# Third layer of an eight-layer transformer kernel: row additions, score maxima and the next layer's routing moved to earlier places between the steps

## What was changed

It touches only where the pieces stand. The additions of batch 2's gathered rows and its norm's statistics go from unit (2,1) into (2,0), those of batch 3 to earlier steps of (2,1). The fronts and queries of batches 2 and 3 stand two steps earlier in (2,1) and (2,2). Of the maxima for unit (2,2), M0 goes from step 7 to step 6; of those for (2,3), M0 and M1 go from step 7 to steps 5 and 6. M3 and MT in (2,0) go from steps 5 and 7 to 3 and 6. Layer 3's stats, norms and fronts of batches 0 and 1 stand wholly in (2,2), and its routing of the first half one step earlier in (2,3). The output projections of the unit before, with their additions (the last two numbers of EPILOGUE), go to earlier steps. On GpSimd four more gathers stand ahead of batch 2's norm and the last six behind it, and the preparation of layer 3's tables follows batch 3's norm.

```diff
 LATE_PLACES = {
-    (2, 0): [((0, 0, 0), "M0", 2, 1), ((1, 1, 0), "M1", 2, 1), ((2, 2, 0), "M2", 2, 1), ((5, 5, 2), "M3", 2, 1),
-             ((7, 5, 7), "MT", 2, 1), ((0, 4.5, 0), "combine0", 1, 2)],
-    (2, 1): [((0, 0.4, 0), "combine1", 1, 2), ((0, 0.6, 0), "stats", 2, 2),
-             ((0, 0.8, 0), "norm", 2, 2), ((4, 0, 4), "front", 2, 2), ((5, 5.5, 5), "Q", 2, 2), ((0, 6.6, 0), "combine0", 1, 3),
-             ((7, 7, 7), "M0", 2, 2), ((7, 7, 7), "M1", 2, 2), ((7, 7, 7), "M2", 2, 2), ((7, 7, 7), "M3", 2, 2),
-             ((7, 7, 7), "MT", 2, 2), ((0, 7.5, 0), "combine1", 1, 3), ((0, 7.5, 0), "stats", 2, 3)],
-    (2, 2): [((0, 0, 0), "norm", 2, 3), ((2, 0, 2), "front", 2, 3),
-             ((3, 3, 3), "Q", 2, 3), ((7, 7, 6), "M0", 2, 3), ((7, 7, 6), "M1", 2, 3), ((7, 7, 7), "M2", 2, 3),
-             ((7, 7, 7), "M3", 2, 3), ((7, 7, 7), "MT", 2, 3)],
+    (2, 0): [((0, 0, 0), "M0", 2, 1), ((1, 1, 0), "M1", 2, 1), ((2, 2, 0), "M2", 2, 1), ((3, 3, 0), "M3", 2, 1),
+             ((6, 3.1, 6), "MT", 2, 1), ((0, 4.5, 0), "combine0", 1, 2), ((0, 4.6, 0), "combine1", 1, 2),
+             ((0, 4.7, 0), "stats", 2, 2)],
+    (2, 1): [((0, 0.1, 0), "norm", 2, 2), ((2, 0, 2), "front", 2, 2), ((3, 3, 3), "Q", 2, 2), ((0, 3.5, 0), "combine0", 1, 3),
+             ((0, 4.5, 0), "combine1", 1, 3), ((0, 4.6, 0), "stats", 2, 3),
+             ((6, 6, 0), "M0", 2, 2), ((0, 6.1, 0), "norm", 2, 3), ((7, 7, 7), "M1", 2, 2), ((7, 7, 7), "M2", 2, 2),
+             ((7, 7, 7), "M3", 2, 2), ((7, 7, 7), "MT", 2, 2)],
+    (2, 2): [((0, 0, 0), "front", 2, 3), ((1, 2, 1), "Q", 2, 3), ((5, 5, 0), "M0", 2, 3), ((6, 6, 0), "M1", 2, 3),
+             ((7, 7, 7), "M2", 2, 3), ((7, 7, 7), "M3", 2, 3), ((7, 7, 7), "MT", 2, 3)],
 }
 SORTED_PLACES = {
-    2: {("stats", 0): (0, 3.2, 0), ("norm", 0): (0, 3.4, 0), ("front", 0): (5, 0, 5), ("stats", 1): (0, 6.1, 0)},
-    3: {("norm", 1): (0, 0.1, 0), ("front", 1): (1, 0, 1), ("R", 0): (2, 2, 3),
-        ("rank", 0): (3, 0, 0), ("slots", 0): (0, 3, 0), ("stats", 2): (0, 5.2, 0)},
+    2: {("stats", 0): (0, 2.2, 0), ("norm", 0): (0, 3.1, 0), ("stats", 1): (0, 3.2, 0), ("front", 0): (4, 0, 4),
+        ("norm", 1): (0, 5.1, 0), ("front", 1): (6.2, 0, 6.2)},
+    3: {("R", 0): (1, 1, 1), ("rank", 0): (2, 0, 0), ("slots", 0): (0, 2, 0), ("stats", 2): (0, 4.2, 0)},
 }
-EPILOGUE = {0: (3.5, 7, 7), (0, 3): (0.2, 3, 3), 2: (3.5, 5, 6), (2, 1): (0.9, 6, 6), (2, 2): (1.5, 5, 6), (2, 3): (0.5, 5, 5),
+EPILOGUE = {0: (3.5, 7, 7), (0, 3): (0.2, 3, 3), 2: (3.5, 5, 6), (2, 1): (0.9, 4, 4), (2, 2): (0.5, 3, 3), (2, 3): (0.5, 4, 4),
             6: (3.5, 7, 7), 7: (3.5, 8, 8)}
...
                 if (which, L, b) == ("in", 2, 2):
                     routed_gather(2, range(0, 16))
-                    routed_gather(3, range(0, 6))
-                if (which, L, b) == ("in", 2, 3):
-                    routed_gather(3, range(6, 16))
+                    routed_gather(3, range(0, 10))
+                if (which, L, b) == ("in", 3, 0):
                     for x in range(4, 8):
                         pool.wait_ge(s_rga[x], 16 * 2 * TOPK)
                     sorted_tables()
...
                 pool.tensor_tensor(rstd[:, n % 2, :], vare[:, n % 2, :], mhalf[:, :], ALU.pow).then_inc(s_rstd, 1)
+                if (which, L, b) == ("in", 2, 2):
+                    routed_gather(3, range(10, 16))
                 if which == "in" and LAYERS[L] == ATTN:
```

## The computation

```python
x = x + _L0_ffn_ref(_layernorm(x), ...)                       # layer 1: 16 experts, 4 chosen for each row
x = x + _L1_xcond_ref(_layernorm(x), ctx, ctx, tau, ...)      # layer 2: attention, 16 heads of 8, 77 keys
x = x + _L1_ffn_ref(_layernorm(x), ...)                       # layer 3: 8 experts, 1 chosen for each row

# attention, for each batch b of 512 rows
scores = (einsum('bhqd,bhkd->bhqk', q, k) * tau + delta) / sqrt(8)
p_attn = softmax(scores, axis=-1)
x = einsum('bhqk,bhkd->bhqd', p_attn, v)
return x @ Wo.T + bo
```

## Baseline

| what | value |
| --- | --- |
| median of 3 runs | 1086.56 us (1082.09 to 1086.96) |
| the profiled execution's own time | 1087.89 us |
| its span in the trace | 1085.8 us |
| its mean granted TensorE clock | 0.818 |
| TensorE busy with matmuls | 758.3 us (70%) |
| VectorE busy | 633.7 us (58%) |
| ScalarE busy | 338.9 us (31%) |
| GpSimd busy | 278.4 us (26%) |
| the 192 reductions of the maxima | 473 ns each, 83.4 us |
| the 96 exponentials | 1017 ns each, 95.7 us |

### Profiler output for the unedited kernel

One profiled execution on the slowest core, in us unless ns is written; L12 is line 12 of the kernel. 1 busy time (PEld: TensorE's weight loads), 2 busy tenths in 40 slices (PEclk: granted clock), 3 DMA queues, 4 the chain that ended last, 5 costly groups with the idle time before them and its releaser, 6 DMA issues. The chain is left out here.

```text
span 1085.8 us, 13412 instructions
## 1 busy us (share of the span) xinstructions
PE 758.3 (70%) x3916; PEld 474.7 (44%) x3916; DVE 633.7 (58%) x2049; ACT 338.9 (31%) x572; POOL 278.4 (26%) x331
## 2 busy tenths in 40 slices
PE   2587762759667647667656738275788688779998
PEld 1123332759566313223545624174565333335554
DVE  6657745335133626755343463887877757667764
ACT  3454420535233226224202111001232356531231
POOL 4140466320515353402133222631011100000000
PEclk9989865869868669667788856676998899889999
DMA  6144022334432330260121100000201111000000
GB/s 162 42 129 170 27 80 84 108 103 112 130 96 67 98 94 15 54 221 24 44 78 44 40 7 1 0 30 36 71 1 44 44 44 45 0 1 11 10 11 11
DMA packets 70784, 64.87 MB, mean 60 GB/s; under 512 B 9076, under 2 KB 62637, under 8 KB 70202
## 3 DMA queue, kind: packets, MB, share of 16 engines
q1 hardware_dynamic: 53178, 47.36, 15.1%
q0 software_dynamic: 5120, 10.50, 3.3%
q10 hardware_dynamic: 12416, 6.16, 1.9%
HBM read 34.94 MB, written 22.54 MB: 53 GB/s over the span
## 5 line engine op out<-in xcount | busy, mean ns | idle before, releaser
L2492 POOL TENSOR_SCALAR s_vare<-s_mv 128x4 f32<-128x4 f32 x40 | 9.2, 230 | 465.9 <-DVE s_mv L1214 465.9
L1309 DVE TENSOR_REDUCE s_nmx<-psum_all 128x4 f32<-128x308 f32 x192 | 83.4, 473 | 57.6 <-PE psum_all L652 34.5
L2065 ACT ACTIVATE s_hT<-psum_all 77x1024 f32<-77x1024 f32 x96 | 95.7, 1017 | 64.8 <-PE psum_all L673 46.4
L652 PE MATMUL psum_all<-s_ks,s_t 128*128 128x308 bf16 x192 | 60.5, 360 | 51.7 <-DVE s_nmx L1309 24.1
L671 PE MATMUL psum_all<-s_t,s_ks 128*77 128x512 bf16 x192 | 84.4, 439 | 10.5 <-ACT s_hT L2065 7.6
L673 PE MATMUL psum_all<-s_t,s_ks 128*77 128x512 bf16 x192 | 82.8, 431 | 0.0
L1570 DVE COPY s_t<-s_arena 128x256 f32 x94 | 21.3, 290 | 102.2 <-remote 49.0
L2398 POOL DMA_INDIRECT s_w<-routed_y,s_cT x64 | 62.0, 968 | 73.1 <-issue 72.4
L900 PE MATMUL psum_all<-s_arena,s_hT 128*128 x376 | 62.2, 301 | 20.9 <-issue 19.5
L2384 POOL DMA_INDIRECT routed_x<-s_x_normed,s_cT x64 | 63.2, 988 | 48.9 <-DVE s_cT L1509 29.4
L693 PE MATMUL psum_all<-s_hT,s_v 77*32 77x512 f32 x384 | 59.0, 689 | 22.8 <-ACT s_hT L2065 22.1
(11 more groups left out here) (315 smaller groups left out, 1622.8 us busy)
## 6 DMA issues: line engine op xcount, KB each, us to landing
s_t<-q_parts SPq DMA_DIRECT2D x60, 128.0 KB, 2.9
routed_y<-s_hT ACTq DMA_DIRECT2D x22, 256.0 KB
s_ks<-s_att SPq DMA_DIRECT2D x72, 77.0 KB, 2.1
s_arena<-in_w SPq DMA_DIRECT2D x2, 2048.0 KB, 13.0
q_parts<-s_qparts SPq DMA_DIRECT2D x10, 384.0 KB
s_h<-routed_x SPq DMA_DIRECT2D x48, 64.0 KB
s_x_normed<-routed_x SPq DMA_DIRECT2D x46, 64.0 KB
routed_x<-s_w SPq DMA_DIRECT2D x34, 64.0 KB
```

The source lines that it names most:

```text
L652: pe.matmul(o, T1[:, u % QS, g, 128 * i:128 * i + 128], KS1[:, HPG * g:HPG * g + HPG, SK * b:SK * b + SK], start=True, stop=True))
L1309: read(job, dve.tensor_reduce(nmx[:, u % 2, i, HPG * g:HPG * g + HPG], PS[:, k, 0:HPG * SK].rearrange("p (h s) -> p h s", h=HPG), AX.X, AL ...
L2065: read(("S", L, b, p), nc.scalar.activation(Eexp[:, (PAIRS * u + p) % ES, :, :], PS[0:SK, k:k + 2, :], ACT.Exp))
```

## On the chip

The kernel now needs 1.4% more time.

The changed kernel takes 1101.28 us (median of 10 runs, 1097.80 to 1106.22) against 1086.76 us before (10 runs, 1079.81 to 1093.35). The ratio is 1.0135 with a 95% interval of 1.0102 to 1.0169: slower by about 14.6 us, where 12 us faster was forecast. The profiled execution took 1095.85 us with a span of 1093.7 us, so its trace shows about 8 of these 14.6 us.

A forecast was written before the change was run, and what follows sets the result against it. The prediction took the kernel, where the change acts, to be bound by a chain, not a busy engine. Savings of 14.5 us less 2.5 us coming back gave 12 us net: 1074.5 us, range 1067 to 1082.

The forecast's parts named there:

- the gathered rows would not be there: In (2,0) and (2,1), unready combines and gathers stop VectorE: three 6 us waits, about 1093 us; slower by over 0.5%: 0.04.
- Both gaps between units shrink: Behind (2,1), query wait (3.5 us) and four reductions (2 us) go, about 5.5; behind (2,2), eight reductions, about 4.
- the first maxima would wait a microsecond or two for the queries: At step 6 of (2,1), M0 may wait a microsecond or two for queries, ahead of runnable scores; covered by the range.
- Routing one step earlier, 3 us: In (2,3), earlier routing starts the scatter an estimated 3 us sooner, with 11 us of idle behind it to shorten.
- The end of (2,0), an estimated 2 us: In (2,0), the last maxima and their transposition move off the end, saving an estimated 2 us.
- what comes back: Twelve maxima among the steps make TensorE wait for VectorE's reductions, a third of 0.49 us or more each: about 2.5 us.

## Looking back

### Why the prediction was wrong

**The main cause.** Four more indirect gathers were placed in the burst that GpSimd issues while unit (2,0) runs, 26 in place of 22. With these four alone moved back the kernel took 1088.75 us in place of 1101.28, and unit (2,0) 32.7 us in place of 39.4. With these four alone added to the kernel before, that unit grew from 32.1 to 37.3 us. During the burst VectorE and ScalarE stand still for 7 to 12.5 us ahead of work whose inputs are ready for most of that time, and the usual pace comes back 4.5 to 5.4 us after the last gather is issued, in all eight traces; a gather takes 1.25 us to issue, so four more hold up the unit by 5 us. That they lengthen the unit is shown from both sides. What they cost in time is less certain: moved back they gave about 11 us by the two ratios (1.0135 and 1.0033), added to the kernel before they took 3.3 us, with an interval (0.9992 to 1.0050) that holds nothing too. Nor are they the whole miss: without these four in the burst the kernel still took 1.0033 of the time before (1.0000 to 1.0065), where a gain of 12 us was forecast. The prediction had no term for what more gathers do to the other engines; it put them at nothing and gave no reason. It feared only that the gathered rows would not be there when VectorE came to add them; that did not happen: VectorE began the additions in (2,0) at 413.73 us without a wait.

**Both gaps between units shrink: right.** Forecast were 5.5 us off the gap behind (2,1) and 4 off that behind (2,2); they went from 14.5 to 8.9 and from 10.9 to 6.7. The fear that the first maxima would wait a microsecond or two for the queries came to 0.40 us.

**Routing one step earlier, 3 us: right in itself.** Layer 3's first transposition came 30.3 us after the start of (2,3) in place of 33.2. It was bought with a front in (2,2): with layer 3's places alone put back, (2,2) was 2.7 us shorter (39.7 us against 42.4) and (2,3) 2.8 us longer.

**The end of (2,0), an estimated 2 us: true in the gap, lost in the unit and the next.** The gap went from 1.2 us to none. With these maxima and their transposition put back to where they were, the unit still took 39.3 us. Moved forward, the transposed maxima stand in ScalarE's list ahead of the unit's last exponential, and TensorE waits for that:

```profile
415.85 0.57 ACT L2055 CAST s_t<-psum_all 32x512 bf16<-32x512 f32 x1 [0.61 <-PE psum_all L660]
...
417.78 1.02 ACT L2065 ACTIVATE s_hT<-psum_all 77x1024 f32<-77x1024 f32 x1
...
418.94 1.07 PE L693 MATMUL psum_all<-s_hT,s_v 77*32 77x512 f32 x8 [3.13 <-ACT s_hT L2065]
```

Behind this wait TensorE's granted clock was 0.72 from 420 to 426 us, in unit (2,1). With the maxima and their transposition put back it was 1.00 there, and (2,1) took 33.9 us in place of 36.4. In the five traces with the transposed maxima ahead of the last exponential, 6 to 14 of (2,1)'s 32 score matmuls took over 0.6 us; in the three with them behind it, none did.

**The step that failed: what comes back, put at 2.5 us.** The prediction priced it by VectorE's reductions alone, a third of 0.49 us or somewhat more each. The steps of the first three units grew by 8.5, 6.3 and 9.2 us, 24.0 in all, against about 13.8 us taken off the three gaps and the routing (1.2 + 5.5 + 4.1 + 2.9): a net loss of 10.2 us in the traces. Of the 24.0, about 5 to 7 us are the gathers. In (2,2) the maxima that the prediction priced cost nothing that the stages can tell: with them put back the stage was 43.6 us, among the 42.4 to 44.6 of the three traces that keep them. The time leaves room for a cost: that kernel took 1094.70 us in place of 1101.28, though the intervals of the two ratios overlap. What it did not price is ScalarE's list. It is worked in order, and a front or a query stands in it ahead of the next exponential while TensorE makes that transposition only behind the scores it is at. In (2,2) the four such pieces waited 2.88, 4.63, 6.11 and 5.86 us (19.5 in all) where the three before waited 2.63, 3.10 and 4.89 (10.6). The last two waits are not the order of ScalarE's list alone: the 6.11 us hold 1.07 in which TensorE waited for VectorE's norm, and in the 5.86 us TensorE made early maxima ahead of the transposition. ScalarE's timeline of (2,2) in the changed kernel:

```profile
462.19 0.59 ACT L2034 COPY s_x_turned<-psum_all 128x512 f32<-128x512 f32 x1 [2.88 <-PE psum_all L608]
...
468.32 0.78 ACT L2048 ACTIVATE s_qf<-psum_all,s_tscale 128x512 f32<-128x512 f32 x1 [4.63 <-PE psum_all L637]
...
478.95 0.59 ACT L2034 COPY s_x_turned<-psum_all 128x512 f32<-128x512 f32 x1 [6.11 <-PE psum_all L608]
...
488.38 0.59 ACT L2034 COPY s_x_turned<-psum_all 128x512 f32<-128x512 f32 x1 [5.86 <-PE psum_all L608]
```

Putting the front and the queries of batch 3 back two steps took 3.1 us off the stage (43.6 to 40.5, both with the maxima last), and putting layer 3's pieces back, with one front in the next unit, took 2.7 us off; (2,2) had lost 5.0. Each is one trace against another, where the same code of (2,2) spread over 2.2 us, and the two were not put back together. What speaks for ScalarE's list beside them is that these waits, in sum, and the stage grow roughly together over the eight traces: 10.4 and 10.6 us of waits with a stage of 37.3, 12.9 with 40.5, 14.8 with 39.7, 16.8 with 43.6, and 19.5 to 21.5 with 42.4 to 44.6. So for (2,2) the list is well supported, and its price is not exactly known. TensorE's clock has a part too that no run separates: in (2,2) of the changed kernel 21 of 32 score matmuls took over 0.6 us, against 7 before. One such starts 0.43 us after the last in place of 0.22, so these are an estimated 3 us of TensorE's time, if all of it leads. Over the eight traces their number grows with the stage as well: 7 and 8 of them with 37.3 us, 17 and 18 with 40.5 and 39.7, 21 to 28 with 42.4 to 44.6.

**What stays open.** Of the 6.3 us that the steps of (2,1) grew by, 2.4 went with the maxima of (2,0) and their transposition put back, and with them the slow score matmuls (0.63 us, where before all took 0.38) and a longer query wait on ScalarE (4.30 us, which became 3.09 again, as before). The rest was not taken apart. The earlier output projections and the earlier additions of gathered rows were not tested alone, and the putting back of all parts at once was not tried. And the times moved more than the traces did: the trace explains 8 of the 14.6 us lost, and 6.7 of the 12.5 us by which the medians with and without the four gathers differ.

### What to carry to other kernels

A piece of work moved from a gap into a loop is priced by every engine's in-order list that it enters, not by its own duration: ask what each engine can't begin until the piece is done, and what the piece itself waits for there. Work on an engine with idle time is not free if others slow down beside it; look in the trace before the change for engines that stand still with their inputs ready, and at what else runs then. A gap that shrank as forecast proves nothing until the stretches between the gaps are measured too.

### What the runs showed of the hardware that was not expected

While GpSimd issues the long burst of indirect gathers, VectorE and ScalarE stand still in unit (2,0): ScalarE 8.1 us in the kernel before and 11.1 us in the changed one ahead of its third exponential, VectorE 9.3 and 8.6 us ahead of a reduction that reads PSUM. No instruction of the kernel is what ends it, and the DMA engines are not full: their share was 0.35 from 390 to 396 us and 0.18 from 396 to 402 in the kernel before. The cause was not found. The Trainium skill (SBUF — State Buffer, section "Who interferes with whom") says that only VectorE and GpSimd share a pair of SBUF ports, and that ScalarE never waits on another engine for SBUF. By that rule the shared ports can't be what stops ScalarE, and the trace, in which it stops about as long as VectorE, fits another cause than these ports. It is not in every burst either, nor in all of this one. In the kernel before, six reductions that start at 373.52 us run in 2.89 us beside the third to fifth gather of the long burst; and ten gathers ran from 424.66 to 437.73 us, and unit (2,1) beside them shows no such wait.

TensorE's granted clock followed these stops. It was 0.50 from 396 to 402 us in the kernel before, behind the wait of 8.50 us, and 1.00 from 408 to 414; in the changed kernel it was 0.50 from 390 to 408 and 0.80 from there to 414. Over the whole program the 192 score matmuls of each of the two kinds took 439 and 431 ns before and 459 and 452 ns after. The Trainium skill (TensorE: Matmul & The Clock Gate, Part 1) names the two levels, 1.2 GHz when idle and 2.4 GHz when busy; the trace agrees, as score matmuls in a row start 0.43 us apart at a granted clock of 0.50 and 0.22 us apart at 1.00.
